# Twelve of sixteen row normalisations as scale and offset on ScalarE instead of VectorE

### What is the reference?

```
x = X                                   # 1024 rows (tokens) x 512
xn = (x - mean(x)) / sqrt(var(x) + eps)           # per row
x = x + small_network(xn) + ternary_ffn(xn)       # layer 0
xn = (x - mean(x)) / sqrt(var(x) + eps)
x = x + masked_linear(xn) + low_rank_ffn(xn)      # layer 1
```

### Which lines change?

For all groups of four tiles but the first, VectorE makes one 128x4 tile `nmr` = -mean * root, and ScalarE writes `XN` = Identity(root * X + nmr) tile by tile, at the same places of the list. A new semaphore `xn_act` counts these tiles for TensorE and GpSimd, and `nmr_ready` counts the products. The first group stays as it was. In layer 1 GpSimd's root also waits until ScalarE has read the root before.

```diff
+        nmr = sb("nmr", [P, TPB])
...
+        xn_act, nmr_ready = sem("xn_act"), sem("nmr_ready")
...
-                    transpose_tile(step, xn_ready, (layer * NBLK + step[1]) * TPB + step[2] + 1)
+                    n = (layer * NBLK + step[1]) * TPB + step[2]
+                    if n < TPB:
+                        transpose_tile(step, xn_ready, n + 1)
+                    else:
+                        transpose_tile(step, xn_act, n - TPB + 1)
...
-                if kind == "xt":
+                if kind == "norm" and step[1:3] != (0, 0):
+                    _, layer, b, t = step
+                    before = layer * NBLK + b - 1
+                    act.wait_ge(nmr_ready, before + 1)
+                    wait_full(act, ("yt" if before >= NBLK else "xt", before % NBLK, t))
+                    act.activation(XN[:, t, :], X[:, b * TPB + t, :], ACT.Identity, bias=nmr[:, t:t + 1],
+                                   scale=root[NBLK][:, t:t + 1]).then_inc(xn_act, 1)
+                elif kind == "xt":
...
-                    dve.wait_ge(root_ready[NBLK], t + 1 if (layer, b) == (0, 0) else
-                                TPB + layer * NBLK + b)
-                    before = layer * NBLK + b - 1
-                    if before >= 0:
-
-                        wait_full(dve, ("yt" if before >= NBLK else "xt", before % NBLK, t))
-                    emit(dve.tensor_scalar(XN[:, t, :], X[:, n, :], mv[:, t, 0:1], root[NBLK][:, t:t + 1],
-                                           ALU.subtract, ALU.mult), xn_ready)
+                    if (layer, b) == (0, 0):
+                        dve.wait_ge(root_ready[NBLK], t + 1)
+                        emit(dve.tensor_scalar(XN[:, t, :], X[:, n, :], mv[:, t, 0:1], root[NBLK][:, t:t + 1],
+                                               ALU.subtract, ALU.mult), xn_ready)
+                    elif t == 0:
+
+                        dve.wait_ge(root_ready[NBLK], TPB + layer * NBLK + b)
+                        emit(dve.scalar_tensor_tensor(out=nmr[:], in0=mv[:, :, 0], scalar=-1.0,
+                                                      in1=root[NBLK][:], op0=ALU.mult, op1=ALU.mult), nmr_ready)
...
                 elif kind == "root":
+                    if step[1] == 1:
+                        pool.wait_ge(xn_act, TPB * (step[2] + 1))
                     inverse_root(NBLK, *step[3:])
```

More of the change, by code:

```diff
@@ L1148, in _ @@
                         n = b * TPB + t
-                        pool.wait_ge(xn_ready, n + 1)
+                        if b == 0:
+                            pool.wait_ge(xn_ready, n + 1)
+                        else:
+                            pool.wait_ge(xn_act, n - TPB + 1)
                         pool.tensor_tensor(X[:, n, :], X[:, n, :], bc[:, BOUT, :],
@@ L1156, in _ @@
                         link(pool.tensor_tensor(bias[:, 0, :], bias[:, 0, :], bias[:, 1, :], ALU.add))
-                    pool.wait_ge(xn_ready, NBLK * TPB + n + 1)
+                    pool.wait_ge(xn_act, (NBLK - 1) * TPB + n + 1)
                     pool.tensor_tensor(X[:, n, :], X[:, n, :], bias[:, 0, :], ALU.add).then_inc(y_biased, 1)
```

### Where does the old version spend its time?

How to read it: one execution, slowest core, us unless ns; L and a number is a source line. 1 busy time by engine, 2 the same in 40 slices (tenths; PEclk the granted TensorE clock), 3 DMA queues, 4 the chain that set the end, 5 groups by cost and what they waited for, 6 DMA issues and landing times.

```text
span 303.6 us, 4378 instructions
## 1 busy us (share of the span) xinstructions
PE 291.7 (96%) x1573; PEld 194.3 (64%) x1573; DVE 175.8 (58%) x270; ACT 118.4 (39%) x197; POOL 159.2 (52%) x184
## 2 busy tenths in 40 slices
PE   6888989999999999999999999989999999999995
PEld 4785547665565657556565655646577888788784
DVE  3784796565725784684545745678887622333303
ACT  1552345453634132444635535223045730146500
POOL 4878259995391311155474284630467585047650
PEclk9795899999999999999999999999999999999999
DMA  7999618108000212010110011210020000200003
GB/s 256 328 286 208 101 35 124 33 1 121 2 0 2 69 36 71 0 35 13 37 35 26 2 35 38 69 35 2 0 69 1 3 1 32 73 35 0 0 2 138
DMA packets 11749, 17.86 MB, mean 59 GB/s; under 512 B 848, under 2 KB 6224, under 8 KB 11728
## 3 DMA queue, kind: packets, MB, share of 16 engines
q1 hardware_dynamic: 6624, 12.49, 12.7%
q0 software_dynamic: 4960, 4.98, 10.1%
q10 hardware_dynamic: 144, 0.12, 0.1%
HBM read 20.46 MB, written 2.10 MB: 74 GB/s over the span
## 4 chain that ended last, share of the span: by engine, by line
PE 85%; POOL 6%; DVE 4%; issue 2%; DMA 1%; ACT 1%; DVEq 0%; POOLq 0%
PE bank L593 15%; PE bank L594 15%; PE bank L690 15%; PE bank L561 8%; PE bank L563 8%; PE bank L562 8%; PE bank L652 5%; PE bank L624 3%; PE bank L630 2%; PE bank L555 2%; DMA early<-in_params 1%; PE bank L643 1%; PE bank L642 1%; PE bank L615 1%; POOL root L1079 1%
## 5 line engine op out<-in xcount | busy, mean ns | idle before, releaser
L1162 POOL TENSOR_TENSOR hidl<-hid,hidh 128x512 f16<-128x512 f32 x28 | 33.3, 1189 | 47.8 <-ACT hidh L756 47.6
L593 PE MATMUL bank<-xh,gatew 128*128 128x512 f16 (+1 forms) x136 | 45.5, 353 | 2.6 <-ACT XT L785 1.4
L594 PE MATMUL bank<-xl,gatew 128*128 128x512 f16 (+1 forms) x136 | 45.4, 353 | 0.0
L593 PE MATMUL bank<-xh,upw 128*128 128x512 f16 (+1 forms) x136 | 44.8, 348 | 0.0
L594 PE MATMUL bank<-xl,upw 128*128 128x512 f16 (+1 forms) x136 | 44.8, 348 | 0.0
L690 PE MATMUL bank<-downw,hidh 128*128 128x512 f16 x112 | 42.5, 380 | 0.0
L690 PE MATMUL bank<-downw,hidl 128*128 128x512 f16 x112 | 42.4, 379 | 0.0
L1168 POOL TENSOR_TENSOR actl<-hid,acth 128x512 fp32r<-128x512 f32 (+1 forms) x22 | 28.7, 1307 | 25.9 <-ACT acth L763 25.7
L1079 POOL TENSOR_TENSOR root<-var,powers 128x4 f32<-128x4 f32 (+1 forms) x25 | 23.6, 949 | 23.5 <-DVE var L942 19.9
L830 ACT ACTIVATE silu<-bank,early 128x512 f32<-128x512 f32 x28 | 19.2, 687 | 41.1 <-PE bank L594 41.1
L1011 DVE SCALAR_TENSOR_TENSOR hid<-bank,early,silu 128x512 f32<-128x512 f32 x28 | 21.0, 751 | 19.8 <-PE bank L594 19.3
(11 more groups left out here) (158 smaller groups left out, 607.1 us busy)
## 6 DMA issues: line engine op xcount, KB each, us to landing
X<-in_x SPq DMA_DIRECT2D x8, 256.0 KB, 5.6
out_x<-X SPq DMA_DIRECT2D x8, 256.0 KB, 2.0
downw<-in_down POOLq DMA_DIRECT2D x2, 896.0 KB, 8.3
stage<-in_v SPq DMA_DIRECT2D x6, 256.0 KB, 2.6
stage<-in_mask SPq DMA_DIRECT2D x4, 256.0 KB, 7.0
upw<-in_up POOLq DMA_DIRECT2D x1, 1024.0 KB, 11.9
gatew<-in_gate POOLq DMA_DIRECT2D x1, 1024.0 KB, 12.5
stage<-in_weight SPq DMA_DIRECT2D x4, 256.0 KB, 2.6
```

Of the source, the lines that this page charges most:

```text
L593: pe.matmul(bank_of(key)[:, c], w, xh[b][:, k, c], start=(k == 0), stop=False)
L594: mm = pe.matmul(bank_of(key)[:, c], w, xl[b][:, k, c], start=False, stop=(k == KT - 1))
L1162: pool.tensor_tensor(hidl[:, n % FT, :], hid[:, n % UNITS, :], hidh[:, n % FT, :], ALU.subtract).then_inc(hid_lo, 1)
```

### How long did it take before?

| what | value |
|---|---|
| time, median of 3 | 305.98 us |
| the profiled execution's own time | 305.49 us |
| its span | 303.6 us |
| TensorE busy | 291.7 us (96%) |
| VectorE busy | 175.8 us (58%) |
| ScalarE busy | 118.4 us (39%) |
| GpSimd busy | 159.2 us (52%) |
| granted TensorE clock from 25 to 40 us, share of full speed | 0.72 |
| granted clock from 40 us on | 1.00 |
| from 220 to 232 us of the span, VectorE / ScalarE busy | 9.40 / 5.50 us |
| a VectorE operation on 128x4 values (line 889) | 0.17 us |

### Did it help?

New time over old: 1.0114, so slower.

The kernel after takes 309.05 us (308.91, 309.05 and 309.58; before 305.89 us, the median of four runs), 3.2 us longer by the medians. The ratio comes out at 1.0114, with a 95% interval of 1.0085 to 1.0142, which is 2.6 to 4.3 us. One further execution took 1052.33 us with TensorE alone several times slower; it is left out here, and since it was the one that was profiled, the profile after is that of a second series of the same kernel. In that series the kernel took 309.13 us against 305.45 us, 3.7 us longer; ratio 1.0136, interval 1.0082 to 1.019. Its four executions took 307.79, 307.90, 310.36 and 310.37 us, so its median lies in a gap of 2.5 us, and a difference of 1 us between two medians is not firm. Its profiled execution took 310.37 us with a span of 308.5 us, one of the longer ones; the profiled execution of before had 305.49 and 303.6.

What follows compares the result with a forecast made beforehand. TensorE, busy 96% of the span, was taken to bound the kernel. The sum was 305.98 + 1.7 + 0.5 = 308.2 us; the prediction was 308.1 us, 8 times in 10 between 306.7 and 309.6.

Steps and rivals of the forecast that it cites:

- TensorE bounds the kernel: Whole kernel: TensorE is busy 96% of the span, so VectorE's saved time pays only where TensorE waits for VectorE.
- The wait in the second layer's block 0: Second layer, block 0: tile 1 comes behind tile 0 and two evictions on ScalarE; 1.7 us of TensorE lost.
- The first layer's block 1: First layer, block 1: ScalarE, at line 756, is free about 30.3, so TensorE goes on at 31.2, 0.5 us later.
- Second layer, block 1: TensorE has no wait, and ScalarE has room: nothing: Second layer, block 1: no TensorE wait and room on ScalarE, so the moved tiles cost nothing.
- The length of a ScalarE tile: Moved tiles on ScalarE: an instruction with scale and offset per row lasts 0.77 to 0.78 us.
- The way to end not slower: ScalarE's tile takes about 0.6 us and an earlier clock rise makes up part of the 1.7 us: 306.9 us.
- The third place: Second layer, block 1: forecast to cost nothing, as TensorE has no wait and ScalarE has room.

### Why the time rose, and where the prediction was right and wrong

The main cause: ScalarE works in program order, and the moved tiles stand in its queue at the places that were right for VectorE. There the first tile of a group waits on ScalarE for the product of mean and root, and what stands behind it waits too. In the second layer's block 0 two evictions, which ran during the root before, now stand between tile 0 and tile 1, and TensorE waits 1.63 us for tile 1. In its block 1 a conversion (`acth`) stands behind the waiting tile, GpSimd's `actl` comes late by it, and TensorE waits 0.99 us. In the profiled executions the two stretches around these places took 1.8 and 1.3 us longer than before, 3.1 of the 4.9 us between their spans. With tile 0 of block 0 moved behind the two evictions and the tiles of block 1 one hidden step later, the same twelve tiles on ScalarE took 306.87 us instead of 309.13 (305.5 before), and of TensorE's waits for ScalarE or GpSimd in the second layer none was left. The Trainium skill says in "PSUM — Partial Sum Buffer", section "Engine vs sequencer instructions", that the queues of ScalarE, VectorE and GpSimd are strict FIFO; these traces agree: an `acth` whose input was ready at 231.47 us started at 234.45, behind a tile that waited until 233.16.

Point by point:

- That TensorE bounds the kernel (96% busy), so that freed VectorE time would bring nothing by itself, held: VectorE's busy time fell by 9.4 us and TensorE's stayed at 291.7, TensorE's wait of 0.8 us for VectorE's `lno` stood as before, and even the kernel without the two new waits of the second layer, at 306.87 us, was not faster than before.
- The wait in the second layer's block 0 held. The forecast was that tile 1 would come behind tile 0 and two evictions and cost 1.7 us; the trace has a wait of 1.63 us there, the stretch around it grew by 1.8, and with this group alone back on VectorE the kernel took 307.5 us and the stretch 171.56 us, as before (171.57).
- The first layer's block 1, forecast at 0.5 us, held in size, in part by luck: TensorE goes on 0.61 us later, and with this group alone back on VectorE the kernel took 308.26 us, 0.9 below. The forecast had ScalarE busy with a conversion until 30.3 us (by its own row, 29.77 and 0.62 long, it is 30.39, which would make 0.65). In the profiled execution ScalarE was free at 28.5 us, since TensorE had run ahead at full clock, and the start at 30.30 was set by the product, which began at 30.10.
- "Second layer, block 1: TensorE has no wait, and ScalarE has room: nothing" is the step that failed. The room was there as a share of busy time (ScalarE was busy 5.5 of the 12 us from 220 to 232 before the change); what counted was what stands behind the waiting tile in the queue. ScalarE stood 2.65 us, the third `acth` came late, GpSimd's `actl` with it, and TensorE got a wait of 0.99 us that it had not had; the stretch grew by 1.3 us. With this group alone back on VectorE the wait was gone, the stretch was 50.44 us (50.35 before), and the kernel took 307.92 us, 1.2 us below the changed kernel. With the tiles one hidden step later ScalarE was as busy as in the changed kernel (19.29 and 19.28 us from 215 to 262 us) and the wait was gone too, so it is the order and not the load.
- The length of a ScalarE tile was forecast at 0.78 us, the length of an eviction with a scale and an offset per row. The tile's row:

```profile
L784 ACT ACTIVATE XN<-X,nmr,root x12: 798/804/815, 30.3 to 238.6; 128x512 f32<-128x512 f32 x12
```

  The median is 804 ns, against 548 on VectorE. By the Trainium skill, "ScalarE: Activation LUTs", section "What ACT_TABLE_LOAD costs", an activation with constants for scale and offset takes 186 ns and 0.833 ns per column, and each of the two that is one value per row about 93 ns more; an estimate from it is 186 + 427 + 186 = 799 ns, and the trace agrees.
- The way to end not slower, a tile of 0.6 us and an earlier rise of the clock, did not come: the tile took 804 ns, and in the five profiled executions with this group of the first layer on ScalarE the `gate` matmuls behind it started at 40.4 to 41.9 us, against 40.0 before.

The forecast terms add up to 2.2 us; 3.2 us were measured in the first series and 3.7 in the second. The third place, put at nothing, cost 1.2 to 1.3 us, which is the size of what the sum lacks (1.0 to 1.5); the time lies in the forecast range of 306.7 to 309.6 us because that was wide enough for a missing term. By medians the three groups put back one at a time give 0.9, 1.6 and 1.2 us. That they add up to 3.7 is in part chance, since the executions of one kernel spread over 0.4 to 2.9 us in these runs; it is the stretches of the traces that carry the split.

Not settled: how much the change adds ahead of 40 us. TensorE waits near 31 us for the first normalised tile of the first layer's block 1, goes on, and reaches the `gate` matmuls near 40 us. What lies between is the same work in every kernel, and its length follows from how long the granted clock is still 0.50 behind the restart:

| profiled execution | goes on at | clock 0.50 behind that for | from there to `gate` |
|---|---|---|---|
| before | 30.65 | 2.7 | 9.36 |
| all three groups on ScalarE | 31.26 | 4.9 | 10.47 |
| tile 0 of block 0 later | 31.39 | 3.0 | 9.49 |
| first layer's block 1 back on VectorE | 30.65 | 0 | 8.04 |
| second layer's block 0 back | 31.02 | 2.8 | 9.39 |
| second layer's block 1 back | 31.06 | 3.4 | 9.72 |
| both positions later | 31.45 | 5.0 | 10.49 |

The low times are read in stretches of 1 us. In every row the last column is 8.04 us plus half of the low time, to within 0.05 us. But kernels with the same instructions up to here differ: 2.7 and 0 us of low clock in the two with VectorE's tiles, 2.8 to 5.0 in the five with ScalarE's. So the restart comes 0.4 to 0.8 us later with the tiles on ScalarE, and whether the change also lengthens the time at the low clock is not shown. The kernel with both positions later is still 1.35 us over before; 0.5 of it stand in the stretches behind 40 us (171.80 against 171.57 and 50.61 against 50.35), 0.8 in its later restart, and the rest is within the spread.

### What carries over to other kernels?

When work moves to another in-order engine, its old place in the list is right for the old engine only. Ask of the new one what it waits for there, and what stands behind it whose consumer is the bounding engine: here the wait for a root, not the 0.8 us of work, cost most of the time: with the tiles behind the evictions and the conversion the kernel took 306.87 us instead of 309.13, against 305.5 before the work moved. A low busy share does not show this; look instead at the first instruction behind the wait and when its result is needed.

### What did the runs show of the hardware that was not expected?

One execution of the changed kernel took 1052.33 us, with ScalarE at its usual speed (the SiLU of 128x512 took 688 ns, 687 before) and VectorE too (751 ns for `hid`, as before), but TensorE several times slower (a 128x512 matmul every 0.84 us, 0.22 at full clock otherwise), while the granted clock in the records was 1.00. From its page:

```profile
span 1050.5 us, 4386 instructions
...
L595 PE MATMUL bank<-xh,gatew 128*128 128x512 f16 (+1 forms) x136 | 128.6, 962 | 1.4 <-ACT XT L798 1.4
L843 ACT ACTIVATE silu<-bank,early 128x512 f32<-128x512 f32 x28 | 19.2, 688 | 235.3 <-PE bank L596 235.3
```

The same matmuls took 353 ns on average before. It happened in one of all the executions, and no run here tells why; the granted clock alone does not show it.

Near 30 us the low clock level cost time behind the wait and none ahead of it. Before the change TensorE ran eight matmuls at one per 0.43 us from 25.5 us (granted clock 0.50 from 26 to 30 us) and then waited 1.50 us for the tile. In the profiled execution after, it ran them at the full clock, was done earlier, and waited 3.97 us for a tile that came by GpSimd's root; the clock was low from its restart until 36.2 us. The higher mean clock ahead of the wait bought nothing.

Some VectorE operations that ran beside a GpSimd operation took much longer. In the kernel with both positions later, the product of 128x4 values took 1.18 us instead of 0.16 and ended with GpSimd's `actl`:

```profile
231.43 1.31 POOL L1186 TENSOR_TENSOR actl<-hid,acth 128x512 fp32r<-128x512 f32 x1
```

The row of the product in the same kernel (duration in ns: least, median, longest; the last of the three starts at 231.57 us, so it ends at 232.75, and the `actl` above at 232.74):

```profile
L914 DVE SCALAR_TENSOR_TENSOR nmr<-mv,root x3: 164/165/1183, 30.3 to 231.6; 128x4 f32<-128x4 f32 x3
```

Before the change the four normalised tiles of the second layer's block 1 took 1.47, 0.55, 0.92 and 0.62 us on VectorE, the first of them from 229.39 us beside an `actl` that ran from 229.26 to 230.57. So VectorE's busy time fell by 9.4 us, where twelve tiles of 0.55 us less three products of 0.16 us would be 6.1; on ScalarE all twelve took 0.80 to 0.82 us. No run separates the cause of the longer ones.
